# An edge block put in another order: one scalar product step, two contraction stretches, W3 on two row halves

### What is the reference?

```python
h = jnp.maximum(_layernorm(x, axis=-1), 0.0)
xs, xv = split(h[col]); es, ev = split(e)                 # 64, 32x3; 8, 8x3
s1 = jnp.einsum('ea,eb,abc->ec', xs, es, W1)
s2 = jnp.einsum('eai,ebi,abc->ec', xv, ev, W2)
v1 = jnp.einsum('ea,ebi,abc->eci', xs, ev, W3)
v2 = jnp.einsum('eai,eb,abc->eci', xv, es, W4)            # each with a constant factor
messages = concatenate([s1 + s2, v1 + v2]) @ Wm + bm
agg = jax.ops.segment_sum(messages, row, num_segments=N_NODES)
upd = jnp.concatenate([h, agg], axis=-1) @ Wu + bu
x = x + h + upd
```

### Which lines change?

The steps of a block become four: one step ES for both scalar replications, with one multiplication of 10 chunks, and then the three vector steps. The contractions of ES stand in one stretch (`contract_e`), and those of the three vector steps in another (`contract_v`), at the start of the next block. W3 loses its zero rows: its halves lie in rows 0 to 63 and 64 to 127, `xs_hi` holds a second copy of the node scalars in rows 64 to 127, and `scalars` issues the two halves one behind the other into banks 6 and 7; bank 7 is that of the messages, so they wait for the copy of the last messages. The source numbers no longer go through the bf16 edge columns and a replication: a transfer per block broadcasts a row of 512 numbers to all partitions (`src_rep`), out of an internal copy made from an input row layout that the host prepares. The edge columns shrink from 112 to 96 rows. The additions on GpSimd move to the start of its next block.

```diff
-SRC_ROW = 3 * DE
-KE = 112
...
-STEPS = 6
-EV0, EV1, OWNERS, ES0, EV2, ES1 = range(STEPS)
+KE = 3 * DE
...
+STEPS = 4
+ES, EV0, EV1, EV2 = range(STEPS)
 EV = (EV0, EV1, EV2)
-REPS = {ES0: (0,), ES1: (1,), OWNERS: (8,), EV0: (2, 3), EV1: (4, 5), EV2: (6, 7)}
-CHUNKS = {ES0: 5, ES1: 5, OWNERS: 0, EV0: 4, EV1: 4, EV2: 4}
+REPS = {ES: (0, 1), EV0: (2, 3), EV1: (4, 5), EV2: (6, 7)}
+CHUNKS = {ES: 10, EV0: 4, EV1: 4, EV2: 4}
...
-AUX_STEP = {1: 0, 2: 1, 3: 2, 4: 3}
-AUX = 4
...
-CONTRACT = {EV2: ES0, ES1: EV2}
...
-ADD_AT = {2: 0, 3: 1}
-MD_STEP = {1: (2, 3), 2: (1, 0), 3: (1, 1), 4: (1, 2)}
+S_ROWS, V_ROWS, SCALARS = range(3)
+AUX = 3
...
+HT, XV2, XS_HI, XV1, Y3_B, Y3_A = range(1, 7)
+COPIES = 6
...
+        srcf_dram = nc.dram_tensor("srcf_dram", (NB, W), F32, kind="Internal").ap()
...
+                for n in range(2):
+                    ld(sp, w3c[S0 * n:S0 * (n + 1), :], w3.rearrange("a (j b) c -> j a (b c)", j=2)[n])
...
             def load_et(k, q):
                 sp.dma_start(et[:, q, :], et_dram[bass.ds(k * KE, KE), :]).then_inc(s_etl[q], 16)
+                sp.dma_start(src_rep[:, q, :], srcf_dram[bass.ds(k, 1), :].to_broadcast([P, W])).then_inc(s_srl[q], 16)
...
-                    sp.wait_ge(s_rep, (k - 2) * STEPS + STEPS)
+                    sp.wait_ge(s_prod, (k - 2) * STEPS + STEPS)
...
+            def edge_block(k, q, with_gather=True):
+
+                if after(k, 1) and (with_gather or k <= NB):
+                    for h in range(2):
+                        add_products(k - 1, 1 - q, h)
                 if with_gather:
-                    wait(s_aux, (k + 1) * AUX)
+                    wait(s_aux, k * AUX + V_ROWS + 1)
...
+            def copy_scalars(k):
+
+                act.wait_ge(s_auxc, k * COPIES + HT)
+                nc.scalar.activation(xs_hi[S0:P, :], ht_raw[0:S0, :], ACT.Copy).then_inc(s_auxc, 1)
...
+            def copy_y3(k, q):
+
+                act.wait_ge(s_aux, k * AUX + SCALARS + 1)
+                nc.scalar.activation(operand[:, q, Y3 + 1, :], ps[:, 7, :], ACT.Copy).then_inc(s_auxc, 1)
+                nc.scalar.activation(operand[:, q, Y3, :], ps[:, 6, :], ACT.Copy).then_inc(s_auxc, 1)
...
@@ -612,30 +623,36 @@
                 if prev:
                     copy_tp(k - 1)
                 if nxt:
+                    copy_rows(k + 1, o, c)
+                if prev:
+                    copy_md(k - 1, o, 0)
+                if nxt:
+                    copy_v2(k + 1, o)
+                if prev:
+                    copy_md(k - 1, o, 1)
+                if nxt:
+                    copy_scalars(k + 1)
+                    copy_v1(k + 1, o)
                     if prev:
                         act.wait_ge(s_same, k)
                     slot_src(k + 1, o)
-                for u in range(STEPS):
-                    if u in MD_STEP:
-                        ago, n = MD_STEP[u]
-                        if after(k, ago):
-                            copy_md(k - ago, o if ago == 1 else q, n)
-                    if nxt and u in AUX_STEP:
-                        copy_aux(k + 1, o, AUX_STEP[u], c)
-                    if nxt and u == 2:
-                        copy_v1(k + 1, o)
                 if nxt3:
-                    act.wait_ge(s_aux, (k + 2) * AUX)
                     slot_dst(k + 3, o)
+                if prev:
+                    copy_md(k - 1, o, 2)
+                    copy_md(k - 1, o, 3)
+                if nxt:
+                    copy_y3(k + 1, o)
...
             def products(k, q, c, u):
                 dve.wait_ge(s_rep, k * STEPS + u + 1)
-                if u == EV0:
+                if u == ES:
+                    dve.wait_ge(s_oper_s[q], (c + 1) * (4 * len(S_BY_DMA) * 16))
                     dve.wait_ge(s_oper_v[q], (c + 1) * (4 * len(V_BY_DMA) * 16))
+                    dve.wait_ge(s_auxc, k * COPIES + XV1)
+                    dve.wait_ge(s_mslot, k + 1)
                     if after(k, 2):
                         dve.wait_ge(s_contr, k - 1)
-                if u == OWNERS + 1:
-                    dve.wait_ge(s_auxc, (k + 1) * AUX)
-                if u == ES0:
-                    dve.wait_ge(s_oper_s[q], (c + 1) * (4 * len(S_BY_DMA) * 16))
+                if u == EV0:
+                    dve.wait_ge(s_auxc, k * COPIES + Y3_A)
                 banks = pair_of(u)
                 op = operand[:, q]
                 f = FIRST[u]
-                if u in (ES0, ES1):
-                    last = v.tensor_tensor(prod[:, q, f:f + 5, :], op[:, XS:XS + 5, :],
-                                           banks[:, 0:1, :].to_broadcast([P, 5, W]), ALU.mult)
+                if u == ES:
+                    shape = [P, 2, 5, W]
+                    last = v.tensor_tensor(prod[:, q, f:f + 10, :].rearrange("p (j n) w -> p j n w", j=2),
+                                           op[:, None, XS:XS + 5, :].to_broadcast(shape),
+                                           banks[:, :, None, :].to_broadcast(shape), ALU.mult)
                 else:
                     i3 = EV.index(u)
                     v.tensor_tensor(prod[:, q, f:f + 2, :], op[:, XV + i3:XV + i3 + 1, :].to_broadcast([P, 2, W]),
                                     banks, ALU.mult)
-                    if u == EV0:
-                        dve.wait_ge(s_auxc, k * AUX + 3)
                     last = v.tensor_tensor(prod[:, q, f + 2:f + 4, :], op[:, Y3:Y3 + 2, :], banks, ALU.mult)
                 last.then_inc(s_prod, 1)
...
-            def owners(k, q):
-
-
-                dve.wait_ge(s_rep, k * STEPS + OWNERS + 1)
+            def owners(k, q, c):
+
+
+                dve.wait_ge(s_srl[q], (c + 1) * 16)
                 dve.wait_ge(s_mslot, k + 1)
                 if after(k, 2):
                     dve.wait_ge(s_md, (k - 2) * 4 + 4)
                 for t in range(G):
                     odd = t % 2
                     hits = same[:, q, t // 2, odd:2 * odd + 1, :].rearrange("p a b -> p (a b)")
-                    last = v.scalar_tensor_tensor(out=hits, in0=pair_of(OWNERS)[:, 0, P * (t - odd):P * (t + 1)],
+                    last = v.scalar_tensor_tensor(out=hits, in0=src_rep[:, q, P * (t - odd):P * (t + 1)],
                                                   scalar=srcf_slot[:, q, 0, t:t + 1],
                                                   in1=upto[:, 1 - odd:2, :].rearrange("p a b -> p (a b)"),
                                                   op0=ALU.is_equal, op1=ALU.mult, accum_out=count[:, t:t + 1])
-                last.then_inc(s_prod, 1)
-                dve.wait_ge(s_prod, k * STEPS + OWNERS + 1)
+                last.then_inc(s_count, 1)
...
             def edge_block(k, q, c):
-                for u in range(STEPS):
-                    if u == OWNERS:
-                        owners(k, q)
-                    else:
-                        products(k, q, c, u)
-                    if u == OWNERS + 1 and after(k, 1):
-                        row_numbers(k - 1, 1 - q)
+                products(k, q, c, ES)
+                owners(k, q, c)
+                products(k, q, c, EV0)
+                if after(k, 1):
+                    row_numbers(k - 1, 1 - q)
+                products(k, q, c, EV1)
+                products(k, q, c, EV2)
...
-            def aux(k, q, c, n):
-
-                if after(k, 1) or n > 0:
-                    pe.wait_ge(s_auxc, k * AUX + n)
-                if n == 0:
+            def rows_to_columns(k, q, c, n):
+
+                if n == S_ROWS:
                     pe.wait_ge(s_gath[q], (c + 1) * (G * 16))
+                    if after(k, 1):
+                        pe.wait_ge(s_auxc, k * COPIES)
                     for t in range(G):
                         r = nc.tensor.transpose(ps[:, 6, P * t:P * (t + 1)], hg[:, q, t, 0:P], ident[:, :])
-                elif n == 3:
+                else:
+                    pe.wait_ge(s_auxc, k * COPIES + HT)
                     for t in range(G):
                         r = nc.tensor.transpose(ps[0:V0, 6, P * t:P * (t + 1)], hg[:, q, t, P:D], ident[:, :])
-                else:
-                    r = mm(ps[:, 6, :], w3c[:, n - 1, :], ht_raw[:, :], start=True, stop=True)
                 r.then_inc(s_aux, 1)
 
+            def scalars(k):
+
+                pe.wait_ge(s_auxc, k * COPIES + XS_HI)
+                if after(k, 2):
+                    pe.wait_ge(s_mdc, (k - 1) * 4)
+                mm(ps[:, 6, :], w3c[0:S0, :], ht_raw[0:S0, :], start=True, stop=True)
+                mm(ps[:, 7, :], w3c[S0:P, :], xs_hi[S0:P, :], start=True, stop=True).then_inc(s_aux, 1)
+
...
-            def contract(k, q, u):
-
-                pe.wait_ge(s_prod, k * STEPS + u + 1)
+            def contract_e(k, q):
+
+                pe.wait_ge(s_prod, k * STEPS + ES + 1)
+                if after(k, 1):
+                    pe.wait_ge(s_tp, k * 2)
+                pr = prod[:, q, FIRST[ES]:FIRST[ES] + 10, :].rearrange("p (j n) w -> p j n w", j=2)
+                for j in range(2):
```

(236 more changed lines are left out.)

11 lines of the change are left out of this document (2 added, 9 removed).

### What did one profiled run look like?

One profiled execution on the slowest core, in us unless ns is written; L12 is line 12 of the kernel. 1 busy time (PEld: TensorE's weight loads), 2 busy tenths in 40 slices (PEclk: granted clock), 3 DMA queues, 4 the chain that ended last, 5 costly groups with the idle time before them and its releaser, 6 DMA issues.

```text
span 2063.6 us, 41829 instructions
## 1 busy us (share of the span) xinstructions
PE 1994.5 (97%) x11478; PEld 1076.3 (52%) x11478; DVE 1774.0 (86%) x3374; ACT 1195.9 (58%) x2455; POOL 1464.4 (71%) x1588
## 2 busy tenths in 40 slices
PE   6999999699999999999999999999999999999995
PEld 5888888444444444444444444444444444444442
DVE  8999999488888888898888888888888888888883
ACT  4777777455555555555555555555555555555551
POOL 4555555358777777778777777787777777777774
PEclk9999999799999999999999999999999999999998
DMA  4999999435444444444444444444444444444442
GB/s 167 349 351 317 319 317 309 151 80 100 93 92 92 92 92 93 95 96 95 95 94 92 92 92 93 92 97 94 94 97 93 92 92 91 93 95 96 94 91 24
DMA packets 187289, 267.92 MB, mean 130 GB/s; under 512 B 39046, under 2 KB 124562, under 8 KB 187260
## 3 DMA queue, kind: packets, MB, share of 16 engines
q1 hardware_dynamic: 111770, 203.22, 31.9%
q0 software_dynamic: 75264, 64.28, 21.7%
q10 hardware_dynamic: 226, 0.10, 0.0%
HBM read 82.80 MB, written 107.58 MB: 92 GB/s over the span
## 4 chain that ended last, share of the span: by engine, by line
PE 84%; ACT 10%; issue 3%; DVE 1%; DMA 1%; POOL 0%; ACTq 0%; SPq 0%; POOLq 0%; DVEq 0%
PE ps L897 10%; PE ps L922 10%; PE ps L924 9%; PE ps L916 9%; PE ps L912 9%; PE ps L887 8%; PE ps L936 6%; PE ps L937 5%; PE ps L939 3%; PE ps L833 3%; ACT prod L527 3%; PE ps L942 3%; PE ps L940 3%; ACT htb L536 3%; PE ps L835 2%
## 5 line engine op out<-in xcount | busy, mean ns | idle before, releaser
L462 POOL DMA_INDIRECT out_rows<-dd_s,row_slot x392 | 624.7, 1594 | 164.0 <-issue 101.4
L452 POOL DMA_INDIRECT hg<-h_dram,dst_slot x392 | 388.2, 990 | 249.3 <-issue 125.6
L767 DVE TENSOR_TENSOR prod<-operand,ps 128x2560 f32<-128x2560 f32 x196 | 552.0, 2816 | 10.1
L771 DVE TENSOR_TENSOR prod<-operand,ps 128x1024 f32<-128x1024 f32 x294 | 357.1, 1215 | 133.8 <-PE ps L897 133.6
L775 DVE TENSOR_TENSOR prod<-operand,ps 128x1024 f32<-128x1024 f32 x294 | 356.6, 1213 | 0.0
L606 ACT ACTIVATE tp<-ps 128x512 f32<-128x512 f32 x196 | 106.4, 594 | 407.3 <-PE ps L924 407.3
L897 PE MATMUL ps<-et,rep 112*128 112x512 bf16 x882 | 291.1, 384 | 6.3 <-DVE prod L767 3.9
L480 POOL TENSOR_TENSOR prod<-prod 128x512 f32<-128x512 f32 x196 | 253.5, 1293 | 6.3 <-DVE prod L775 2.7
L589 ACT ACTIVATE operand<-ht_raw 32x512 f32<-32x512 f32 x392 | 245.9, 627 | 5.9
L580 ACT ACTIVATE operand<-ps 32x512 f32<-32x512 f32 x392 | 230.1, 587 | 7.1 <-PE ps L885 3.7
L897 PEld LDWEIGHTS ps<-et,rep 112*128 112x128 bf16 x882 | 78.5, 98 | 280.5 <-issue 146.2
(11 more groups left out here) (116 smaller groups left out, 2983.4 us busy)
## 6 DMA issues: line engine op xcount, KB each, us to landing
operand<-ht_raw SPq DMA_DIRECT2D x1176, 64.0 KB
h_dram<-prod SPq DMA_DIRECT2D x49, 640.0 KB, 5.3
out_rows<-prod SPq DMA_DIRECT2D x49, 640.0 KB, 3.6
prod<-in_x SPq DMA_DIRECT2D x27, 640.0 KB, 6.8
prod<-in_x SPq DMA_DIRECT2D x22, 560.0 KB, 5.0
et_dram<-et_w SPq DMA_DIRECT2D x49, 224.0 KB, 5.4
et<-et_dram SPq DMA_DIRECT2D x98, 112.0 KB
hg<-h_dram,dst_slot POOLq DMA_INDIRECT x392
```

Source lines behind the costliest of these rows:

```text
L452: pool.indirect_dma_start(out=hg[:, q, t, :], out_offset=None, in_=h_dram, in_offset=bass.IndirectOffsetOnAxis(ap=dst_slot[:, q, t:t + 1], ...
L462: pool.indirect_dma_start(out=out, out_offset=bass.IndirectOffsetOnAxis(ap=row_slot[:, q, t:t + 1], axis=0), in_=dd_s[:, q, t, :], in_offs ...
L767: last = v.tensor_tensor(prod[:, q, f:f + 5, :], op[:, XS:XS + 5, :], banks[:, 0:1, :].to_broadcast([P, 5, W]), ALU.mult)
L771: v.tensor_tensor(prod[:, q, f:f + 2, :], op[:, XV + i3:XV + i3 + 1, :].to_broadcast([P, 2, W]), banks, ALU.mult)
```

### How long did it take before?

| | before |
|---|---|
| time, median of 3 runs | 2065.1 us (2064.92 to 2065.13) |
| profiled execution, its time / its span | 2065.36 us / 2063.6 us |
| PE busy | 1994.5 us (97%) |
| DVE busy | 1774.0 us (86%) |
| GpSimd (POOL) busy | 1464.4 us (71%) |
| ScalarE (ACT) busy | 1195.9 us (58%) |
| mean granted TensorE clock | 0.989 |
| chain that ended last | PE 84%, ACT 10%, issue 3% |

### What was predicted before the run?

PE's own list was taken to bound each block, about 16.5 us: 1.3 us taken away, waits of 0.58 and 0.25 us added, net about 0.45 us in 98 blocks, 44 us. Forecast 2021 us, between 1995 and 2068.

### What happened to the run time?

Change in run time: +1.1%.

The changed kernel takes 2089.35 us (median of 4 runs, 2087.88 to 2089.48), against 2065.11 us before: 1.0113 of it, with a 95% interval of 1.0096 to 1.0131. It is 1.1% longer, 24 us, where 44 us less were forecast, and it lies above the range given (1995 to 2068 us).

A forecast was written before the change was run, and what follows sets the result against it.

The forecast's parts named there:

- PE's own list sets the block: Edge pass: PE is busy 1615.99 of 1620 us, so a block lasts as long as PE's work, about 16.5 us.
- Two W3 halves run side by side: W3 in each block: two row halves overlap on PE, so one of two matmuls vanishes, about 0.8 us.
- Fewer replications 0.2 us, one contraction stretch in place of two 0.3 us: PE per block: one replication less and pairs for singles save about 0.2 us; W1 and W4 in one stretch about 0.3 us.
- The waits, 0.58 us before W3 and 0.25 us for those between the message groups: PE per block: W3 waits 0.58 us for the last messages' copy; less covered waits between message groups add an estimated 0.25 us.
- Net: -0.45 us forecast: Edge-pass block: work taken off PE less waits added makes it about 0.45 us shorter, 44 us in 98 blocks.
- The strongest way to the other side: W3 halves run one behind the other: 0.8 us not gained, +0.35 us a block, about 2100 us; slower in all 0.21.
- Operand transfers only just in time: DVE's first multiplication needs all twelve operand transfers, 7.49 us to issue; they arrive in time, if only just.
- The first pass gains about 2 us: First pass, before the edge pass: fewer edge rows and less preparation give perhaps 2 us.

### Why was the prediction wrong?

The main cause, outright: the change took work off PE, but it laid three of the four message groups of a block close before a group that may start only once ScalarE has copied those messages out of their bank of PSUM, the memory that PE writes its results to. PE now waits for that round trip three times per block, which costs 1.27 us counted from start to start (some 0.9 us of it idle by the profile), more than the 0.97 us of work that went. Exchanging the W3 halves with the replication behind them, so that one of these waits is filled, brought the kernel from 2089.35 to 2036.78 us; filling all three, with GpSimd's scatters moved apart so that its additions come in time, brought 1997.16 us.

- *PE's own list sets the block: right.* Before, PE was idle 4 us of 1620 in the edge pass. Two changes on PE moved the time by about what the trace gave: 52.6 us for 50 forecast in the exchange, 68.8 us for 62 with W3 back on all rows. A third did not: with other work of PE laid into all three waits the kernel took 2049.64 us where 2000 were forecast, because PE then waited 0.58 us a block for GpSimd; with GpSimd's scatters moved apart as well, PE's list set the block again (1997.16 us).
- *Two W3 halves run side by side: right; the size, 0.8 us a block, was somewhat high.* The halves start 0.01 us apart, and the pair takes 1.07 us where two matmuls on all rows had taken 1.70 us: 0.63 us. I had let the second vanish at no price; the pair moves the next group by more than a single one did (0.85 us). With W3 put back on all rows in the new order the kernel took 2158.16 us, 0.70 us a block more. The Trainium skill, page "TensorE: Matmul & The Clock Gate", section "Part 3: Packing small matmuls — row/col tiling", says that matmuls on different row groups of the array overlap, with starts some 4 ns apart. On the starts the trace agrees: they are 0.01 us apart.
- *Fewer replications 0.2 us, one contraction stretch in place of two 0.3 us: right in kind,* 0.31 and 0.28 us measured. Not in the sum: the messages and transposes lost 0.25 us through their new neighbours (three of the six groups are 0.05 to 0.11 us longer to the next start). Work taken away was so 0.97 us, not 1.3 us.
- *The waits, 0.58 us before W3 and 0.25 us for those between the message groups: here the sum failed.* They measured 0.78 and 0.49 us. The gap of 0.58 us had been read from the end of a message matmul to the start of the next group. But a matmul that waits for nothing starts before the one ahead of it has ended: such a message group takes 0.92 us to the next start where nothing is waited for, and 1.70 us before W3. The wait costs the gap and also this overlap, 0.16 us. And of the two waits that another group was to cover, each left about a quarter of a us: from the end of the messages over ScalarE's copy (0.44 us) to the next group pass 0.53 to 0.61 us, and one replication (0.53 us from start to start) or four transposes (0.44 us) fill less than that, since they start 0.16 us before the messages end.
- *Net: -0.45 us forecast, +0.30 us measured.* Both sides of the sum erred towards a faster kernel, the work taken away by 0.33 us and the waits by 0.44 us. A difference of two terms of about 1 us each was forecast to a few tenths, and the range did not allow for both to be off.
- *The strongest way to the other side, halves that run one behind the other, did not come; the time came out slower for another reason,* waits that the prediction itself had named and sized too small. That its 2100 us lies near the measured time is chance.
- *Operand transfers only just in time: no matter.* In the kernel after, PE waited for nothing of DVE's from 600 to 1600 us. With the replication moved ahead of W3, DVE's scalar step, which needs these transfers, shows no wait there either, and the time fell with PE's list.
- *The first pass gains about 2 us: right,* 1.9 us; the 2021 us leave it out (2065 less 44).

The Trainium skill, page "Perfetto Trace Analysis", section "Optimizing Tensor Performance", asks that independent groups of matmuls rotate through different PSUM banks, so that the copy out of one overlaps the next group's work. The trace shows the price where they don't: all four message groups and the second W3 half use bank 7, and the waits of 0.78, 0.24 and 0.25 us are those for its copy. (The second message group stands behind the copy of the first, the last behind that of the third, W3 behind that of the last.) No run gave any of them another bank.

### What carries over to other kernels?

Where one engine's order sets the time, look at each pair of neighbours in a new order: a group that may start only when another engine has copied out the bank of the group just ahead costs the whole round trip, and the distance from start to start of the same groups, with and without the wait, gives its price; the idle time that the profile prints is less than that (0.62 us against 0.78 here). Before such an order is given up, exchange neighbours: the same work gave 2089, 2050, 2037 and 1997 us in four orders. And when the first engine's gaps are closed, the second longest list shows itself, here GpSimd's, whose own waits had not mattered until then.

### What did the runs show of the hardware?

Two f32 matmuls on 64 rows each, with 128 weight columns and 512 columns of data, took 1.07 us together from their start to the next group's, into two banks; on 128 rows, with zero rows, the two took 2 x 0.85 us at two places before, and 1.79 us one behind the other in the new order.

A wait of PE that the profile shows as 0.62 us cost 0.78 us from start to start, since the last 0.16 us of the matmul ahead, which otherwise overlap the next group, stood alone.

In this program the third adding scatter of a block waits until the two ahead of it have landed. Placed with one gather between, it waited 1.5 us (86.8 us in 57 blocks); with three gathers between, no such wait is left among GpSimd's in the trace of the fastest kernel.
